# Key sums and masks for the eight best first keys of each head, placed by small TensorE products

**Trace summary.** How to read it: one execution, slowest core, us unless ns; L and a number is a source line. 1 busy time by engine, 2 the same in 40 slices (tenths; PEclk the granted TensorE clock), 3 DMA queues, 4 the chain that set the end, 5 groups by cost and what they waited for, 6 DMA issues and landing times. The chain is left out here.

```text
span 1476.6 us, 20248 instructions
## 1 busy us (share of the span) xinstructions
PE 944.5 (64%) x6472; PEld 616.9 (42%) x6473; DVE 1228.8 (83%) x3136; ACT 469.3 (32%) x1077; POOL 288.6 (20%) x332
## 2 busy tenths in 40 slices
PE   1534366676758484848565756667575848575996
PEld 1314243444434252525253534344443425342885
DVE  2787999999999989898989999999999998661453
ACT  0311324151505151423324241515050514142443
POOL 2011111111111111111111111111111111116675
PEclk9657568686858586868677686868585868686999
DMA  9355444545444554444444544444545445422332
GB/s 330 92 108 98 86 93 83 102 85 97 90 89 90 97 97 89 90 89 93 86 93 84 105 85 94 86 93 86 97 88 98 90 89 99 95 73 61 46 46 29
DMA packets 63639, 137.42 MB, mean 93 GB/s; under 512 B 7296, under 2 KB 33440, under 8 KB 63424
## 3 DMA queue, kind: packets, MB, share of 16 engines
q0 software_dynamic: 38416, 121.14, 42.4%
q1 hardware_dynamic: 22848, 13.33, 3.3%
q10 hardware_dynamic: 2288, 1.85, 0.4%
HBM read 16.22 MB, written 11.48 MB: 19 GB/s over the span
## 5 line engine op out<-in xcount | busy, mean ns | idle before, releaser
L370 POOL DMA_DIRECT2D coef<-m x208 | 178.2, 857 | 1081.9 <-DVE m L1101 550.0
L1085 DVE TENSOR_TENSOR g<-sims 128x1024 f32<-128x1024 f32 x256 | 311.5, 1217 | 2.3 <-ACT sims L776 0.9
L1101 DVE SCALAR_TENSOR_TENSOR m<-g,tau 128x1024 f32<-128x1024 f32 x224 | 287.8, 1285 | 20.8 <-DMA coef<-m 13.1
L468 PE MATMUL banks<-mask_q,ident_b 128*128 128x256 bf16 x256 | 71.5, 377 | 204.8 <-DVE smax L1171 171.5
L888 ACT ACTIVATE pT<-banks 128x768 f32<-128x768 f32 x128 | 103.0, 807 | 70.2 <-PE banks L501 70.0
L515 PE MATMUL banks<-pT,vaug 128*32 128x256 f32 (+1 forms) x1024 | 120.8, 362 | 6.7 <-ACT pT L888 4.9
L1171 DVE TENSOR_REDUCE smax<-banks 128x6 f32<-128x768 f32 x128 | 118.4, 952 | 5.1 <-PE banks L472 3.2
L468 PEld LDWEIGHTS banks<-mask_q,ident_b 128*128 128x128 bf16 x256 | 18.7, 111 | 238.4 <-DVE smax L1171 198.2
L625 PE MATMUL banks<-cst,coef 128*128 128x128 f32 x256 | 74.7, 389 | 59.4 <-DMA coef<-m 59.4
L625 PEld LDWEIGHTS banks<-cst,coef 128*128 128x128 f32 x256 | 61.6, 296 | 63.8 <-DMA coef<-m 63.8
L835 ACT ACT_TABLE_LOAD x16 | 20.5, 1283 | 196.3 <-PE banks L601 196.3
(11 more groups left out here) (197 smaller groups left out, 2052.8 us busy)
## 6 DMA issues: line engine op xcount, KB each, us to landing
coef<-m POOLq DMA_DIRECT2D x208, 512.0 KB, 4.5
w_sb<-in_L_ffn_w POOLq DMA_DIRECT2D x2, 2048.0 KB, 19.3
xs<-xsorted SPq DMA_DIRECT2D x39, 65.0 KB
xsorted<-hid POOLq DMA_DIRECT2D x5, 455.0 KB, 9.0
xn1rows<-xn SPq DMA_DIRECT2D x16, 128.0 KB, 3.1
out_dram<-xall SPq DMA_DIRECT2D x16, 128.0 KB, 1.8
xall<-in_L_attn_hidden_states SPq DMA_DIRECT2D x3, 640.0 KB, 29.2
coef<-in_shape_constants SPq DMA_DIRECT2D x1, 1024.0 KB, 9.7
```

Source lines behind the costliest of these rows:

```text
L370: pool.dma_start(coef[:, t, :], m[:, u % RING, :], accum_op=ALU.add).then_inc(head_added[t], 16)
L468: mm(diag, ident_b[:], mask_q[:], start=True, stop=False, skip_group_check=True)
L1085: tt(gu.rearrange("p (a b) -> p a b", a=NKEYS), bc(sm[:, h, 0, :], 2, NKEYS), bc(sm[:, h, 1, :], 1, NKEYS), ALU.add).then_inc(s.l0_own, 1)
L1101: stt(dst, gu, tau[:, u:u + 1], gu, ALU.is_ge, ALU.mult).then_inc(s.l0_mask, 1)
```

**Old kernel.**

- median of three runs: 1476.22 us
- profiled execution, own time: 1478.69 us
- span of its profile: 1476.6 us
- TensorE (PE) busy: 944.5 us (64%)
- its weight loads (PEld): 616.9 us (42%)
- VectorE (DVE) busy: 1228.8 us (83%)
- ScalarE (ACT) busy: 469.3 us (32%)
- granted TensorE clock, mean: 0.753
- adding DMAs into `coef`: 208 of 512 KB

**Reference program.**

```python
q = (xn @ w_q.T).reshape(b, t, H, 2, DK)              # H = 8, DK = 128
sim1 = einsum('bthd,hkd->bthk', q[..., 0, :], keys[:, :, 0, :])   # 32 first keys
sim2 = einsum('bthd,hkd->bthk', q[..., 1, :], keys[:, :, 1, :])   # 32 second keys
s1, i1 = top_k(sim1, 8); s2, i2 = top_k(sim2, 8)
all_idx = i1[..., :, None] * 32 + i2[..., None, :]
all_sc = s1[..., :, None] + s2[..., None, :]
fs, pk = top_k(all_sc.reshape(b, t, H, 64), 8)
fi = take_along_axis(all_idx, pk)
hidden = gelu(einsum('btd,bthkd->bthk', xn, expert_down[fi])) * relu(fs)
out = einsum('bthk,bthkd->btd', hidden, expert_up[fi])
```

**Change tried.** The sums are formed for the eight best first keys of a head only, against all 32 second keys: 64 (head, rank) rows x 32 second keys per token instead of 8 x 1024. The mask is taken on those in place. TensorE turns them, so that (head, rank) lies on the partitions, and ScalarE copies the result into `scoredT`. The indices of the best first keys (`max_index`) are turned too, and VectorE compares them with 0 to 31 (`chosenT`). For each token a product of a 64 x 32 piece of `chosenT` with a 64 x 32 piece of `scoredT` puts the sums at their places in the 32 x 32 experts, with the first key on the partitions and four groups of 64 tokens beside each other there. Down and up projections are cut into the same four groups. The adding DMAs are gone; the expert weights w1 and w2 of the routed layer are loaded after the rounds into the buffers of `scored` and `chosenT`; the probabilities use one pair of PSUM banks instead of two. The diff, cut:

```diff
-        g = sb("g", [P, GRING, NEXP])
-        m = sb("m", [P, RING, NEXP])
-        coef = sb("coef", [P, TB, NEXP])
+        scored = sb("scored", [P, TB, NKEYS * RANKS])      # RANKS = PH * TOPK = 64
+        scoredT = sb("scoredT", [P, P * NKEYS])
+        chosenT = sb("chosenT", [P, P * NKEYS])
+        up = sb("up", [P, NKEYS, D])                       # the table four times, once per 32 partitions
...
-                    pool.dma_start(coef[:, t, :], m[:, u % RING, :], accum_op=ALU.add).then_inc(head_added[t], 16)
...
-                for c in range(EC // 2):
+                for c in range(4):
                     if c >= 2:
                         pe.wait_ge(s.l0_hid, i * 4 + (c - 1))
-                    for h in range(2):
-                        e = 2 * c + h
-                        ins = mm(bank[1 + c % 2][:, h * 256:(h + 1) * 256], downT[:, e * P:(e + 1) * P],
-                                 xrT[:, 256:512], start=True, stop=True)
+                    for k in range(NKEYS // 4):
+                        b = c * (NKEYS // 4) + k
+                        for r in range(4):
+                            ins = mm(bank[1 + c % 2][r * NKEYS:(r + 1) * NKEYS, k * GROUP:(k + 1) * GROUP],
+                                     downT[:, b * NKEYS:(b + 1) * NKEYS], xrT[:, S + r * GROUP:S + (r + 1) * GROUP],
+                                     start=True, stop=True)
                     ins.then_inc(s.l0_down_ps, 1)
...
-            def l0_turn_coef_0(m_, f, a, q):
-            def l0_turn_coef_1(a):
...
+            def l0_turn_first(i, a):
+                pe.wait_ge(s.l0_tau, i + 1)
+                if a is not None:
+                    pe.wait_ge(s.l0_x1, a + 1)
+                for t in range(TB):
+                    ins = mm(bank[7][t * RANKS:(t + 1) * RANKS, 0:P], first[:, t, :], ident, start=True, stop=True)
+                ins.then_inc(s.l0_first_ps, 1)
+
+            def l0_turn_scored(i, c):
+                if c == 0:
+                    pe.wait_ge(s.l0_mask, i * TB + TB)
+                if c == 1:
+                    pe.wait_ge(s.l0_first, i + 1)
+                if c >= 2:
+                    pe.wait_ge(s.l0_mT, i * NFILL + (c - 1))
+                for k in range(FILL):
+                    b = c * FILL + k
+                    for t in range(TB):
+                        ins = mm(bank[6 + c % 2][t * RANKS:(t + 1) * RANKS, k * P:(k + 1) * P],
+                                 scored[:, t, b * RANKS:(b + 1) * RANKS], ident, start=True, stop=True)
+                ins.then_inc(s.l0_mT_ps, 1)
+
+            def l0_place(i, n):
+
+                if n == 0:
+                    pe.wait_ge(s.l0_mT, i * NFILL + NFILL)
+                    pe.wait_ge(s.l0_chosen, i + 1)
+                else:
+                    pe.wait_ge(s.l0_hc, i * 2 + 1)
+                for k in range(2):
+                    for o in range(PIECE):
+                        for r in range(4):
+                            t, e = r // 2, (k + r // 2) % 2
+                            tok = (r % 2) * GROUP + (2 * n + e) * PIECE + o
+                            ins = mm(bank[6 + e][r * NKEYS:(r + 1) * NKEYS, o * NKEYS:(o + 1) * NKEYS],
+                                     chosenT[t * RANKS:(t + 1) * RANKS, tok * NKEYS:(tok + 1) * NKEYS],
+                                     scoredT[t * RANKS:(t + 1) * RANKS, tok * NKEYS:(tok + 1) * NKEYS],
+                                     start=True, stop=True)
+                ins.then_inc(s.l0_coef_ps, 1)
 
             def l0_up(a):
+                if a == 0:
+                    pe.wait_ge(s.loaded_up, 16 * 4)
+                else:
+                    pe.wait_ge(s.l1_max, a * NPAIR)
+                pe.wait_ge(s.l0_hc, a * 2 + 2)
+                for c in range(4):
+                    for k in range(NKEYS // 4):
+                        b = c * (NKEYS // 4) + k
+                        for r in range(4):
+                            ins = mm(bank[4 + r][r % 2 * GROUP:(r % 2 + 1) * GROUP, 0:D],
+                                     hid[r * NKEYS:(r + 1) * NKEYS, c, k * GROUP:(k + 1) * GROUP],
+                                     up[r * NKEYS:(r + 1) * NKEYS, b, :], start=(b == 0), stop=(b == NKEYS - 1))
                     ins.then_inc(s.l0_up_ps, 1)
...
+            def l0_first(i):
+                act.wait_ge(s.l0_first_ps, i + 1)
+                if i:
+                    act.wait_ge(s.l0_chosen, i)
+                copy(firstT[:], bank[7][:, 0:P]).then_inc(s.l0_first, 1)
+
+            def l0_turned_scored(i, c):
+                act.wait_ge(s.l0_mT_ps, i * NFILL + (c + 1))
+                if c == 0 and i:
+                    act.wait_ge(s.l0_coef_ps, i * 2)
+                copy(scoredT[:].rearrange("p (t b) -> p b t", b=NKEYS)[:, c * FILL:(c + 1) * FILL, :],
+                     bank[6 + c % 2].rearrange("p (b t) -> p b t", t=P)).then_inc(s.l0_mT, 1)
...
+                for h in range(PH):
+                    ins = v.max_index(first_u[:, t, h, :], top[:, t, 2 * h, :], sims[:, i % 2, t, 2 * h, :])
+                c.need(c.did(ins))
+                c.did(cp(first[:, t, :], first_u[:, t].rearrange("p h k -> p (h k)")))
...
-            def l0_unit(i, u):
...
+            def l0_scored(i, t):
+
+                if t == 0:
                     v.wait_ge(s.l0_tau, i + 1)
+                    if i:
+                        v.wait_ge(s.l0_mT_ps, i * NFILL)
+                sm = sims[:, i % 2, t].rearrange("p (h s) k -> p h s k", s=2)
+                tp = top[:, t].rearrange("p (h s) k -> p h s k", s=2)
+                g = scored[:, t].rearrange("p (b h r) -> p h b r", h=PH, r=TOPK)
+                tt(g, bc(tp[:, :, 0, :], 2, NKEYS), bc(sm[:, :, 1, :], 3, TOPK), ALU.add).then_inc(s.l0_sum, 1)
+                v.wait_ge(s.l0_sum, i * TB + (t + 1))
+                for h in range(PH):
+                    ins = stt(g[:, h], g[:, h], tau[:, t * PH + h:t * PH + h + 1], g[:, h], ALU.is_ge, ALU.mult)
+                ins.then_inc(s.l0_mask, 1)
+
+            def l0_chosen(i):
+
+                v.wait_ge(s.l0_first, i + 1)
+                if i:
+                    v.wait_ge(s.l0_coef_ps, i * 2)
+                tt(chosenT[:].rearrange("p (t a) -> p t a", a=NKEYS), bc(firstT[:], 2, NKEYS),
+                   bc(cst[:, C_IOTAST:C_IOTAST + NKEYS], 1, P), ALU.is_equal).then_inc(s.l0_chosen, 1)
+
+            def l0_weigh(i, n):
+                v.wait_ge(s.l0_hid, i * 4 + 4)
+                v.wait_ge(s.l0_coef_ps, i * 2 + (n + 1))
+                h = hid[:].rearrange("p c (b q) -> p (c b) q", q=GROUP)[:, :, 2 * n * PIECE:2 * (n + 1) * PIECE].rearrange(
+                    "p b (k q) -> p k b q", k=2)
+                tt(h, banks[:, 6:8, :].rearrange("p k (q b) -> p k b q", b=NKEYS), h, ALU.mult).then_inc(s.l0_hc, 1)
...
             def body(f, m_, a, q):        # TensorE
                 if a is not None:
-                    l0_turn_coef_1(a)
                     l0_up(a)
...
+                for c in range(NPAIR):
+                    if q is not None:
+                        l1_prob(q, c, a)
+                    if c == 0 and f is not None:
+                        l0_project(f, m_)
+                    if c == 1:
+                        if a is not None:
+                            l1_front(a, f, m_)
+                        if f is not None:
+                            l0_search(f, a, 0)
+                    if c == 2 and f is not None:
+                        l0_search(f, a, 1)
+                    if m_ is not None:
+                        l0_turn_scored(m_, c)
+                    if f is not None:
+                        if c == 4:
+                            l0_attention_1(f, a)
+                        if c == 5:
+                            l0_attention_2(f)
+                        if c == 6:
+                            l0_attention_3(f)
+                    if q is not None:
+                        l1_values(q, c)
                 if a is not None and a == B - 1:
                     rank()
-                if f is not None:
-                    l0_attention_1(f, a)
-                l1_heads(q, a, 5, 5)
-                if f is not None:
-                    l0_attention_2(f)
-                l1_heads(q, a, 6, 6)
-                if f is not None:
-                    l0_attention_3(f)
-                l1_heads(q, a, 7, 7)
+                if m_ is not None:
+                    l0_place(m_, 0)
                 if f is not None:
                     l0_attention_4(f)
                 if a is not None:
                     l1_turn(a, f, q)
+                if m_ is not None:
+                    l0_place(m_, 1)
                 if q is not None:
                     l1_turn_values(q)
                 for c in range(NPAIR):
                     if c == 3 and q is not None:
                         l1_out(q, f)
                     if a is not None:
-                        l1_score(a, c)
-                if m_ is not None:
```

(207 more changed lines are left out.)

55 lines of the change are left out of this document (19 added, 36 removed), and 3 rows, old and new, of the table S_.

**Outcome.** Slower: a run takes 1.6% more time than it did.

| | before | after |
|---|---|---|
| median | 1477.39 us (4 runs) | 1499.78 us (4 runs, 1495.66 to 1504.88) |
| ratio after / before | | 1.0155, 95% interval 1.0125 to 1.0186 |
| profiled execution, own time; its span | 1478.69; 1476.6 us | 1495.66; 1493.8 us |
| TensorE / its weight loads / VectorE / ScalarE busy | 944.5 / 616.9 / 1228.8 / 469.3 us | 1132.9 / 784.7 / 907.3 / 577.8 us |
| granted TensorE clock, mean | 0.753 | 0.839 |

A forecast was written before the change was run, and what follows sets the result against it. TensorE's in-order queue was to replace VectorE as the limit: its stages were put at about 86.5 us a round against 76, sixteen rounds of 10.5 more, 1476 + 168 = 1644 us; predicted 1640 us, range 1400 to 1870.

The forecast's parts named there:

- the mechanism of the prediction: In the rounds: VectorE falls by some 23 us to about 48 and no longer sets the round; the work goes to TensorE.
- the price of the small products: On TensorE: an estimated 35 ns for each small pass with its small load, from a quarter of 65 ns plus a fixed part.
- the sum built on it: TensorE's in-order queue per round: about 86.5 us against 76, so sixteen rounds of 10.5 more, 168 us.
- heads with projections and turns: TensorE's queue in a round: heads with projections 25.8 us as before, plus 8 for the 64 turns.
- placing: TensorE's queue in a round: 256 placing products, each a pair of fp32 passes, take 18 us.
- turning queries and keys: TensorE's queue in a round: turning queries and keys takes 2.5 us.
- scores: The scores' stage of a round: 23.7 us before, 12 without VectorE's sums and masks in it.
- maxima: The maxima in a round's queue on TensorE: 3 us.
- down and up: TensorE's queue in a round: 128 down and 128 up products, pairs of fp32 passes, take 18 us together.
- The strongest other way named: Placing-type passes start every 25 ns, TensorE keeps full clock: round about 71 us, kernel 1400 us; faster overall got 0.35.

**Why the prediction was right in its direction and wrong in its size.**

**The measured outcome, +22 us, comes from the end of the kernel.** With the last two rounds put back as before, and all else as changed, the kernel took 1477.67 us, 0.9989 of the time before (0.9973 to 1.0005). In the two profiles the end is 26.8 us longer and the 15 rounds are 13.7 us longer, while the start is 23.3 us shorter. Of the end, 5.9 us are the longer up projection (9.6 against 3.7), which stayed. Three things in the diff touch the rest; they were put back together, so what each is worth alone is open. The products with the ranks of the tokens stand on TensorE behind the eighth head pair instead of the fifth: VectorE stood idle for 11.7 us before it could read them. The probabilities have one pair of PSUM banks (accumulators), not two, and the products with the values follow at once: in these rounds TensorE waits for ScalarE's exponential at each head pair. And VectorE copies the values ahead of its normalisation. The last round, in which only the head pairs are left, shows the second thing. First the kernel before, then the changed one; the last row of each is a window with the busy times of TensorE, its loads, VectorE, ScalarE and GpSimd, the granted clock and the DMA share:

```profile
1341.36 0.84 PE L515 MATMUL banks<-pT,vaug 128*32 128x256 f32 x8
1342.90 0.84 PE L515 MATMUL banks<-pT,vaug 128*32 128x256 f32 x8
1350.71 0.36 DVE L1189 RECIPROCAL orec<-banks 128x32 f32<-128x32 f32 x1 [17.28 <-PE banks L523]
1333.40:1350.70 17.30, 15.88 (x150) 7.26 (x150) 0.03 (x1) 7.47 (x10) 13.03 (x15) 0.81 0.17 54
```

```profile
1352.14 1.50 PE L500 MATMUL banks<-pT,vaug 128*32 128x256 f32 x8 [0.90 <-ACT pT L896]
1355.84 1.50 PE L500 MATMUL banks<-pT,vaug 128*32 128x256 f32 x8 [0.90 <-ACT pT L896]
1377.65 0.36 DVE L1200 RECIPROCAL orec<-banks 128x32 f32<-128x32 f32 x1 [32.48 <-PE banks L508]
1345.20:1377.60 32.40, 23.89 (x150) 9.57 (x150) 0.00 (x0) 7.47 (x10) 21.01 (x22) 0.50 0.17 53
```

A head pair takes 3.7 us instead of 1.5, with a wait of 0.9 us in each, and the granted clock is 0.50, the lower of the two levels (1.2 GHz), instead of 0.81. That round is 15.2 us longer. In the changed kernel the chain of waits runs through these head pairs up to the first routed tokens; in the kernel before, and with the two rounds put back, it runs through the scattering DMAs. The prediction had no term for the end, and none for the start. So its direction was luck in good part: the rounds, on which it rested, gave less than the start took away.

**The rounds hardly moved, because TensorE took over what VectorE gave up.** A round went from 77.4 to 78.3 us, while VectorE lost 20 us of work a batch (1228.8 to 907.3 us in all; 23 a round were forecast). With VectorE's 4.4 us comparison left out the median time fell by 6 us, inside the spread, so VectorE has slack there. That TensorE's work stands on the chain is shown too: with half of the placing products left out the kernel took 1379.71 us, with half of the up products left out 1452.33 us. So the mechanism of the prediction, VectorE freed and TensorE the new limit, held in the main. It didn't hold everywhere: of the chain of waits TensorE has 46%, VectorE 24%, ScalarE 13%. In the scores' stage VectorE is busy for 13.25 of 14.0 us, and in the 6.5 us of the norm for 5.85.

**The step that failed is the price of the small products and the sum built on it**: 86.5 us a round, from 35 ns for each small pass, and 16 x 10.5 = 168 us. Measured against its terms, in one round of the trace (652.8 to 733.7 us, at 80.9 us longer than the mean of 78.3):

| term | predicted | measured |
|---|---|---|
| heads with projections and turns | 33.8 | 30.3 |
| placing | 18 | 5.2 + 5.5 |
| turning queries and keys | 2.5 | 4.6 |
| scores | 12 | 14.0 |
| maxima | 3 | 2.4 |
| down and up | 18 | 9.4 up, then 6.5 of VectorE's norm, behind which 5.5 of down are hidden |
| turns of the inputs | none | 2.1 |

Placing is the term that was mis-sized: 18 us were predicted, 10.7 measured in this round and 9.7 in the mean of all batches (88.1 us busy and 67.8 of waits called issue, over 16). That is 8.3 us a round, or 133 of the 168 us. The other terms cancel in this round. Two smaller slips stand beside it. The predicted terms add to 87.3 us, not 86.5. And a stretch of 76.0 us stood for a round of the kernel before, where the mean is 77.4, which is 22 us over 16. The count of 96 weight loads a round before was 88 in the trace, which no term rests on.

The estimate put one price on all small passes, and they differ. Placing passes, on different parts of the array, start every 9.6 ns, load included; then TensorE stands in a wait called issue, and over a whole block a pass takes 20 ns (5.2 us for 256). The down products, with loads of 32 columns and 64 moved, took 17 ns. The up products, with loads of 64 columns and 128 moved, took 37 ns, just above the 35 assumed. Their weight loads are busy 146 of 150 us, which fits a limit by loads, but no run isolated that.

The Trainium skill, page "TensorE: Matmul & The Clock Gate", section "Packing small matmuls", says that products on different tiles of the array overlap and start about 4 ns apart. This trace agrees in kind, with 9.6 ns for a pass and its load. The same page, section "Wait — 56ns, not 53.3ns?", states that starts never come closer than about 25 ns; here they do, and the measurement decides.

**The 20 ns are a matter of how many products there are, not of columns.** With the same columns moved by half as many placing products, the kernel took 1397.23 us instead of 1499.78, the two blocks 4.2 us a round instead of 9.7, and their waits called issue fell from 67.8 us to 0.7. A packet of the instruction queue lies inside such a gap, though not in every one, and the queue's traffic rose from 0.77 to 2.97 MB. The waits also go by count. With half of the placing products the queue moved 149 packets instead of 181, for 4096 passes and 4096 loads fewer, so a packet holds 256 instructions, which is 128 passes with their loads. And in the three blocks that have two waits, the second comes exactly 128 passes behind the first, as here:

```profile
313.61 1.22 PE L626 MATMUL banks<-scoredT,chosenT 64*32 64x32 f32 x120
316.19 1.29 PE L626 MATMUL banks<-scoredT,chosenT 64*32 64x32 f32 x128 [1.36 <-issue]
320.19 0.33 PE L626 MATMUL banks<-scoredT,chosenT 64*32 64x32 f32 x8 [2.71 <-issue]
```

That the wait is the fetch of instructions fits all of this; no run changed the fetch alone. The Trainium skill, page "Runtime: NRT & Kernel Launch", section "Terms", says that an engine's instruction memory is refilled in blocks of 16 KiB; 2.97 MB in 181 packets agrees.

**The strongest other way named, 1400 us, needed 25 ns a pass and the full clock.** Placing came out below that, down products too. But the rounds also held terms that the sum for this case had too small: 9.4 us of up products at 37 ns and the norm behind them. The granted clock rose only from 0.753 to 0.839.

**Relief of VectorE alone is worth less than its size.** The kernel before with half of its sums and masks took 1366.45 us: VectorE had 255 us less to do, the kernel gained 112. Then the 13 adding DMAs of a batch, 5.0 us each in a row, were 65 us of a round of 69.8 and the largest part of the chain of waits. The change removes them as well, and the prediction gave this no price. Its first up projection comes 23.3 us earlier; whether that is due to these DMAs or to VectorE's lighter work, no run shows.

**What to carry to other kernels.**

When work moves from one engine to another, sum the new chain stage by stage and count the instructions, not only the columns: a burst of small products ran at 9.6 ns each for some 110 to 250 passes and then stood still for up to 2.7 us. Wider products, half as many, took that back here. And read the first and last rounds by themselves: a reorder and a pair of PSUM banks fewer cost 22 us, 1.5% of the kernel, in the last two rounds, where little or no other work stands between the head pairs.

**What the runs showed of the hardware that was not expected.**

- fp32 passes of 64 x 32 weights with 32 columns moved, alternating between the halves of the rows and four column groups, start every 9.6 ns with their loads; with 64 columns moved they take 15.5 to 18 ns.
- Gaps called issue, 35 with 67.8 us in all and 2.7 at most, follow such bursts, 128 passes apart where a block has two; with blocks of 128 passes there were five in the whole kernel, 4.3 us in all.
- In the last round, with a wait of 0.9 us in each head pair, the granted clock was 0.50, where without these waits it was 0.81.
- VectorE's mask on 256 elements in runs of 8 took 480 ns, on 1024 in a row 1285 ns: 1.9 against 1.25 ns an element.
- ScalarE's copy of 512 PSUM elements into strided places took 1058 ns (`scoredT`), where a copy of 512 in a row (`xrT`) takes 597 ns.
